# Window-attention scores on eight array tiles over four PSUM banks, turned probabilities in the score banks, attention output copied each superstep

**Trace summary.** The page is one execution under the profiler, slowest core; times in us unless marked ns, Lnnn a source line. Parts: engine busy times, 40 slices in busy tenths (PEclk is TensorE's granted clock), DMA queues, the critical chain, the costliest instruction groups (busy, mean ns, idle before and its releaser), DMA issues.

```text
span 963.6 us, 28648 instructions; the slowest of 8 cores (956.9 to 963.6 us)
## 1 busy us (share of the span) xinstructions
PE 898.6 (93%) x10813; PEld 610.7 (63%) x10813; DVE 646.4 (67%) x2229; ACT 602.8 (63%) x1987; POOL 333.2 (35%) x244
## 2 busy tenths in 40 slices
PE   1989889999999999999999999999999999999987
PEld 1666656666665756676665656676766666666654
DVE  5565388656866688655776778856776766666653
ACT  4272386657667577566577768575676756666663
POOL 4140033367422022366732012354842103333332
PEclk9999899999999999999999999999999999999998
DMA  8113212130241322211213142302023040321211
GB/s 183 35 37 79 48 34 56 41 78 15 49 81 45 69 62 65 56 36 49 56 39 79 42 91 61 65 2 55 23 41 75 16 95 26 69 72 46 64 45 29
DMA packets 58863, 53.16 MB, mean 55 GB/s; under 512 B 10196, under 2 KB 55960, under 8 KB 58728
## 3 DMA queue, kind: packets, MB, share of 16 engines
q1 hardware_dynamic: 57380, 50.64, 23.1%
q10 hardware_dynamic: 1348, 0.71, 0.4%
HBM read 31.11 MB, written 20.28 MB: 53 GB/s over the span
## 4 chain that ended last, share of the span: by engine, by line
PE 73%; DVE 10%; ACT 6%; issue 6%; POOL 3%; DMA 1%; SPq 0%; POOLq 0%; ACTq 0%; DVEq 0%
PE bank L1354 13%; PE bank L1235 10%; PE bank L1340 10%; PE bank L1164 9%; PE bank L1187 8%; PE bank L1317 7%; PE bank L1172 7%; PE bank L1293 3%; ACT sq L686 2%; ACT prob L651 2%; DVE msc L830 2%; DVE prob L1093 2%; POOL prob L615 1%; PE bank L1262 1%; DVE psums L1000 1%
## 5 line engine op out<-in xcount | busy, mean ns | idle before, releaser
L651 ACT ACTIVATE prob<-msc,nmx 128x196 f32<-128x196 f32 x588 | 263.2, 450 | 21.3 <-DVE nmx L830 11.9
L615 POOL TENSOR_TENSOR prob<-prob,rden 128x784 f32<-128x784 f32 x85 | 126.9, 1493 | 372.8 <-DVE rden L1088 372.8
L660 ACT ACTIVATE probT<-bank 112x512 f32<-112x512 f32 x211 | 125.1, 593 | 192.8 <-PE bank L1354 192.5
L830 DVE CUSTOM_DVE_ANT_0 msc<-bank,bmask 128x196 f32<-128x196 f32 x588 | 177.0, 356 | 63.7 <-PE bank L1340 61.0
L1354 PE MATMUL bank<-id_s,prob 128*112 128x128 f32 x1176 | 182.2, 280 | 17.4 <-POOL prob L615 9.9
L1354 PEld LDWEIGHTS bank<-id_s,prob 128*112 128x112 f32 x1176 | 126.6, 133 | 74.2 <-issue 43.7
L583 POOL TENSOR_TENSOR nrm<-nrm,nhalf 112x16 f32<-112x16 f32 x46 | 134.3, 2932 | 61.3 <-DVE nrm L1017 61.3
L1164 PE MATMUL bank<-xband,qk_s 96*128 96x448 f32 x336 | 139.6, 541 | 0.3 <-DVE kpad L913 0.3
L1340 PE MATMUL bank<-kpad,qwin 32*64 32x196 f32 x2352 | 132.9, 337 | 1.1 <-DVE kpad L906 0.8
L1235 PE MATMUL bank<-wq,xtok 97*112 97x288 f32 x448 | 121.1, 409 | 3.5 <-ACT qwin L705 1.6
L651 ACT ACTIVATION_READ_ACCUMULATOR prob<-msc,nmx 128x1 f32 x588 | 112.6, 191 | 0.0
(11 more groups left out here) (141 smaller groups left out, 1076.7 us busy)
## 6 DMA issues: line engine op xcount, KB each, us to landing
vring<-value_map SPq DMA_DIRECT2D x256, 73.5 KB
value_map<-vst SPq DMA_DIRECT2D x56, 168.0 KB
out<-xbuf SPq DMA_DIRECT2D x56, 168.0 KB, 2.0
xbuf<-in_x SPq DMA_DIRECT2D x12, 672.0 KB, 6.0
xbuf<-in_x SPq DMA_DIRECT2D x4, 336.0 KB, 7.5
mask_scratch<-in_table SPq DMA_DIRECT2D x48, 1.5 KB
wq<-in_w1t ACTq DMA_DIRECT2D x2, 192.0 KB
mask_scratch<-bmask SPq DMA_DIRECT2D x1, 294.0 KB
```

The lines of the kernel that those rows point to most:

```text
L615: nc.gpsimd.tensor_tensor(four, four, rden[:, k % 2, :, None].broadcast_to([128, 4, NK]), ALU.mult)\
L651: last = nc.scalar.activation(prob[:, n % PROBS, j, 0:NK], msc[:, n % SCORED, j, :], ACT.Exp, bias=nmx[:, n % SCORED, j:j + 1], scale=-1.0 ...
L660: nc.scalar.activation(probT[:, d % 2, 0:m], turned_bank(img, d)[0:KA, 0:m], ACT.Copy).then_inc(s_trs[d % 2].sem, 1)
L830: last = nc.vector.tensor_tensor_reduce(out=msc[:, n % SCORED, j, :], in0=psS[j][:, NK * (n % 2):NK * (n % 2) + NK], in1=bmask[:, pair, :] ...
```

**Timings so far.**

- median, us: 963.03
- span of the profiled execution, us: 963.6 (slowest of 8 cores; 956.9 to 963.6)
- granted TensorE clock, die 0, die 1: 0.994, 0.991
- TensorE matmul busy: 898.6 us, 93%, 10813 records
- TensorE weight loads busy: 610.7 us, 63%
- VectorE busy: 646.4 us, 67%
- ScalarE busy: 602.8 us, 63%
- GpSimd busy: 333.2 us, 35%
- chain that ended last: TensorE 73%, VectorE 10%, ScalarE 6%, issue 6%, GpSimd 3%
- value projection, L1172: 448 records of 192 columns, 85.6 us busy

**Reference program.**

```python
def _L1_conv_ref(x, qkv_w, qkv_b, proj_w, proj_b, bias_table):
    heads, win, dh, p = 6, 7, 32, 3
    qkv = einsum('bcyx,oc->boyx', x, qkv_w) + qkv_b
    q, k, v = split(qkv)
    q = (q * dh ** -0.5).reshape(B, heads, dh, H, W)
    kp, vp = (padded by 3 on each side, per head)
    attn = stack([einsum('bhdyx,bhdyx->bhyx', q, kp[:, :, :, dy:dy+H, dx:dx+W]) for dy, dx in the 49 offsets], axis=2)
    attn = softmax(attn + bias_table, axis=2)
    out = sum over the 49 offsets of attn[:, :, i] * vp[:, :, :, dy:dy+H, dx:dx+W]
    return einsum('bcyx,oc->boyx', out.reshape(B, C, H, W), proj_w) + proj_b

x = x + layer0(group_norm(x)); x = x + _L1_conv_ref(group_norm(x), ...)
```

**Modification.** The scores of the second duo of a superstep swap the two column groups (`e ^ d % 2`), so the two duos use eight tiles, and each unit of a superstep writes its own bank: four banks in place of two. The mask gets a second copy with its halves swapped, and the attention reads the swapped columns. The separate turn bank and the turns as jobs go: the turned probabilities lie in the first two score banks. So before the scores TensorE waits until both turned duos of the superstep before are copied, and before each turn it waits for the maxima that free the bank. Both turns stand together, ahead of the jobs. The attention output of a superstep lies in 128 columns of one bank and is copied by ScalarE every superstep, where before it was copied twice a band. The output projection has three matmuls in place of two, the pair of 448 columns for heads 4 and 5 becoming one for the even and one for the odd windows. Keys of both halves lie in one padded tile with shared frames, and query windows of pair 2 in half the space.

```diff
@@ -152,7 +154,6 @@
 
     jobs = {g: [] for g in range(-SS, SS * B + ATTEND + 3)}
 
-    alone = {g: [("turn",) + divmod(2 * (g - TURN) + 1, STEPS)] for g in range(TURN, SS * B + TURN)}
     cluster = [cluster_jobs(img) for img in range(B)]
     attention = [attention_jobs(img) for img in range(B)]
...
@@ -167,8 +168,6 @@
         if g >= 0 and len(jobs[g]) > 1 and jobs[g][0][0] == "tok" and jobs[g][1][0] != "tok":
 
             jobs[g][0:2] = jobs[g][1::-1]
-        if not jobs[g] or jobs[g][0][0] in ("mean", "sums", "shift"):
-            jobs[g] = alone.get(g, []) + jobs[g]
     return jobs
 
 
@@ -176,7 +175,7 @@
 END = max(JOBS) + 1
 BY = {"qk": ("act", "dve", "dve"), "v": "act", "proj": "dve", "shift": "dve", "mean": "dve", "centres": "dve",
       "spread": "dve", "pixels": "dve", "feat": "act", "tok": "dve", "sums": "dve", "simT": "dve", "sumsT": "dve",
-      "agg": "dve", "gout": "dve", "out0": "dve", "turn": "turned"}
+      "agg": "dve", "gout": "dve", "out0": "dve"}
 
 
...
@@ -243,8 +242,8 @@
 
         xbuf = [sb(f"xbuf{n}", [HC + 1, 2, NPIX]) for n in range(2)]
         xband = sb("xband", [HC + 1, 2, 2, BAND])
-        kpad = sb("kpad", [128, 2, WP * WP])
-        qwin = sb("qwin", [128, 3, 2, NBAND, QB * QB])
+        kpad = sb("kpad", [128, KROWS * KROW + QB * (NBAND - 1)])
+        qwin = sb("qwin", [128, 3, NBAND + (NBAND + 1) // 2, QB * QB])
         vring = sb("vring", [KA, VRING, NBAND, PAIRS * VW])
         vst = sb("vst", [TOK, 2, BAND // TOK, PAIRS * VW])
...
@@ -254,8 +253,8 @@
         den = sb("den", [128, 2, 4])
         rden = sb("rden", [128, 2, 4])
 
-        ochan = sb("ochan", [128, 2, BAND])
-        bmask = sb("bmask", [128, PAIRS, NK])
+        ochan = sb("ochan", [128, 3, BAND])
+        bmask = sb("bmask", [128, 2, PAIRS, NK])
 
 
...
@@ -304,7 +304,7 @@
 
         bank = [ctx.enter_context(nc.psum_tensor(f"bank{i}", [128, 512], F32)) for i in range(8)]
 
-        psS, psT, psO, psX = bank[0:2], bank[2], bank[3:5], bank[5:8]
+        psS, psO, psX = bank[0:4], bank[4], bank[5:8]
 
         def rows(a, w=W):
...
         s_tr = Signal("probabilities_turned", STEPS)
         s_trs = [Signal(f"turned_probabilities_copied_{n}", SS) for n in range(2)]
-        s_av = Signal("attention_ready", 2 * NBAND)
-        s_on = Signal("attention_copied", 3 * NBAND)
-
-        def turned_bank(img, d):
-            return psX[INDEX["turn", img, d] % 3] if ("turn", img, d) in INDEX else psT
+        s_av = Signal("attention_ready", SS)
+        s_on = Signal("attention_copied", SS)
+
+        def slot(img, d):
+
+            b, c, pair = DUOS[d][0]
+            return ((NBAND * img + b) % 2, c) if pair < 2 else (2, 4 * (b % 2) + c // 2)
+
+        def slots(lo, hi, part, n, k):
+
+            return ochan[lo:hi, part, :].rearrange("p (r n c) -> p n r c", n=NBAND, c=QB)[:, n:n + k]
 
         def probabilities(k):
...
@@ -386,6 +393,15 @@
         s_job = Signal("side_jobs_filled")
         s_emp = {e: Signal(f"side_jobs_emptied_by_{e}") for e in ("act", "dve")}
         s_two = Signal("queries_of_pair_2_copied", NBAND)
+
+        def key_rows(lo, hi, half, row, n, col, w):
+
+            first = ((PAD + H) * half + row) * KROW + col
+            return kpad[lo:hi, first:first + n * KROW].rearrange("p (r c) -> p r c", c=KROW)[:, :, 0:w]
+
+        def window(c, pair):
+
+            return c if pair < 2 else NBAND + c // 2
 
         def place(u):
...
@@ -657,27 +676,31 @@
             def copy_turned(img, d):
                 m = 256 * len(DUOS[d])
                 act.wait_ge(s_tr.sem, s_tr.at(img, d + 1))
-                nc.scalar.activation(probT[:, d % 2, 0:m], turned_bank(img, d)[0:KA, 0:m], ACT.Copy).then_inc(s_trs[d % 2].sem, 1)
-
-            def copy_attention(img, d):
-
-                was = NBAND * img + (LAST_FOUR.index(d) if d in LAST_FOUR else LAST_TWO.index(d)) - 1
-                if was >= 0:
-                    act.wait_ge(s_job.sem, INDEX["proj", was // NBAND, was % NBAND, 1] + 1)
-                if d in LAST_FOUR:
-                    b = LAST_FOUR.index(d)
-                    act.wait_ge(s_av.sem, s_av.at(img, 2 * b + 1))
-                    nc.scalar.activation(ochan[:, 0, :].rearrange("p (r n c) -> p n r c", n=NBAND, c=QB),
-                                         psO[0][:, 0:BAND].rearrange("p (n r c) -> p n r c", n=NBAND, c=QB),
-                                         ACT.Copy).then_inc(s_on.sem, 1)
-                    return
-                b = LAST_TWO.index(d)
-                act.wait_ge(s_av.sem, s_av.at(img, 2 * b + 2))
-                for e in range(2):
-                    q = slice((b + e) % 2, None, 2)
-                    dst = ochan[0:64, 1, :].rearrange("p (r n c) -> p n r c", n=NBAND, c=QB)[:, q]
-                    src = psO[1][64 * e:64 * e + 64, 0:BAND].rearrange("p (n r c) -> p n r c", n=NBAND, c=QB)[:, q]
-                    nc.scalar.activation(dst, src, ACT.Copy).then_inc(s_on.sem, 1)
+                nc.scalar.activation(probT[:, d % 2, 0:m], psS[d % 2][0:KA, 0:m], ACT.Copy).then_inc(s_trs[d % 2].sem, 1)
+
+            def copy_attention(img, step):
+
+                two = (2 * step, 2 * step + 1)
+                act.wait_ge(s_av.sem, s_av.at(img, step + 1))
+                for d in two:
+                    b = DUOS[d][0][0]
+
+                    was = NBAND * img + b - 2
+                    if d == FIRST[b] and was >= 0:
+                        act.wait_ge(s_job.sem, INDEX["proj", was // NBAND, was % NBAND, 1] + 1)
+                    if d == LAST_FOUR[b] + 1 and was >= -1:
+                        act.wait_ge(s_job.sem, INDEX["proj", (was + 1) // NBAND, (was + 1) % NBAND, 1] + 1)
+                (part, n), (part1, n1) = slot(img, two[0]), slot(img, two[1])
+                if part == part1 and n1 == n + 1 and len(DUOS[two[1]]) == 2:
+                    last = nc.scalar.activation(slots(0, 128, part, n, 2), psO[:, 0:128].rearrange("p (n r c) -> p n r c", n=2, c=QB),
+                                                ACT.Copy)
+                else:
+                    for d in two:
+                        p = 64 * len(DUOS[d])
+                        last = nc.scalar.activation(slots(0, p, *slot(img, d), 1)[:, 0],
+                                                    psO[0:p, 64 * (d % 2):64 * (d % 2) + 64].rearrange("p (r c) -> p r c", c=QB),
+                                                    ACT.Copy)
+                last.then_inc(s_on.sem, 1)
 
             def squares(img, done, pieces):
...
@@ -748,9 +773,8 @@
                 for img, d in now[0:1]:
                     exponent(img, d, 0)
                     exponent(img, d, 1)
-                for img, d in duos(g - ATTEND):
-                    if d in LAST_FOUR or d in LAST_TWO:
-                        copy_attention(img, d)
+                if duos(g - ATTEND):
+                    copy_attention(*divmod(g - ATTEND, SS))
                 if lay:
                     for part, (lo, hi) in enumerate(PARTS):
...
@@ -828,14 +852,16 @@
                     dve.wait_ge(s_exp.sem, n - SCORED + 1)
                 for j, (_, _, pair) in enumerate(DUOS[d]):
                     last = nc.vector.tensor_tensor_reduce(
-                        out=msc[:, n % SCORED, j, :], in0=psS[j][:, NK * (n % 2):NK * (n % 2) + NK], in1=bmask[:, pair, :],
+                        out=msc[:, n % SCORED, j, :], in0=psS[2 * (n % 2) + j][:, 0:NK], in1=bmask[:, n % 2, pair, :],
                         scale=-1.0, scalar=3.0e38, op0=ALU.add, op1=ALU.min, accum_out=nmx[:, n % SCORED, j:j + 1])
+                    if n % 2 == 0 and j == 0:
+                        last.then_inc(s_max0.sem, 1)
                 last.then_inc(s_max.sem, 1)
 
             def copy_turned(img, d):
                 m = 256 * len(DUOS[d])
                 dve.wait_ge(s_tr.sem, s_tr.at(img, d + 1))
-                nc.vector.tensor_copy(probT[:, d % 2, 0:m], turned_bank(img, d)[0:KA, 0:m]).then_inc(s_trs[d % 2].sem, 1)
+                nc.vector.tensor_copy(probT[:, d % 2, 0:m], psS[d % 2][0:KA, 0:m]).then_inc(s_trs[d % 2].sem, 1)
 
             def shift(img, g):
...
@@ -1072,10 +1096,7 @@
                     for img, d in second:
                         copy_turned(img, d)
 
-                by_itself = [job for job in JOBS[g] if job[0] == "turn"]
-                if by_itself:
-
-                    copy_second()
+                copy_second()
                 urgent = [job for job in JOBS[g] if job[0] == "mean" and job[2] == 1 or job[0] == "shift" and job[2] == 0]
                 for job in urgent:
                     empty(job)
@@ -1103,13 +1124,8 @@
                 own = [job for job in JOBS[g] if emptier(job) == "dve" and job not in urgent]
 
                 early = [job for job in own if job == JOBS[g][0]]
-                if early and early[0][0] == "qk" and early[0][3] == 2:
-                    empty(early[0], copy_second)
-                else:
-                    for job in early:
```

(119 more changed lines are left out.)

18 lines of the change are left out of this document (9 added, 9 removed).

**Effect.** Run time went up by 4.6%.

| | before | after |
|---|---|---|
| median, us | 962.94 | 1006.93 |
| ratio, 95% interval | | 1.0456 [1.0437, 1.0476] |
| span of the profiled execution, us | 963.6 | 1002.8 |
| TensorE matmul busy, us | 898.6 | 885.3 |
| TensorE idle (span less busy), us | 65.0 | 117.5 |

A forecast was written before the change was run, and what follows sets the result against it. The prediction took TensorE, busy for 93% of the span, to bound the kernel. Its sum was 963 - 35 + 3 + 10 = 941 us, put at 939 us as the turns standing together may save a little more; range 918 to 964 us.

The forecast's parts named there:

- Step 1: Score matmuls on TensorE: eight tiles make the weight loads the limit, saving 0.24 us a superstep, 35 us over 147.
- Step 2: Output projection on TensorE: a third matmul for the same columns costs some 0.03 us a split, 3 us over 112 records.
- Step 3: First turn of a superstep waits for VectorE's first maximum: 0.5 us in a fifth of 147 supersteps, 15 us.
- The 5 us taken off for waits on the single turn bank: Turns on TensorE: waits on the single turn bank go, some 5 us less, set against 15 us of new waits.
- a way to a slower kernel: First turns: VectorE late by 0.6 us in nearly every superstep costs 88 us against 35, some 1010 us; slower 0.10.
- Step 4: TensorE's granted clock: the prediction has no term for it.

**Why the prediction was wrong.**

The prediction said 939 us (918 to 964) and faster; measured were 1006.9 us, 4.6% slower than 962.9 us.

**The main cause.** The turned probabilities share two banks with the scores, so TensorE may not turn before VectorE has taken the maxima of the same superstep. Put alone into the kernel before, that wait makes it 1006.8 us instead of 963.7 us, a loss of 43 us. With the turns of the changed kernel back in a bank of their own, borrowed from the jobs, so that they wait for no maximum, the kernel takes 981.4 us against 1005.3 us of the kernel before with as few job banks, so the rest of the change gains. Before, TensorE could turn while VectorE was still up to 2 us behind with other work (2.1 us was the longest wait with the wait put in alone); the new wait makes every such delay TensorE's own. The sizes in the changed kernel, each from a trace or a run, add up: 43.6 us less for the scores, 58.6 us more for VectorE and 29 us more for the granted clock that fell make 1007 us out of 963 us.

**Step 1, the scores on eight tiles.** The prediction took 0.24 us less a superstep, 35 us, from the weight loads' pace and from the fold sums that stream into four column groups. Measured: 0.54 us instead of 0.82 us from the first score load to the first attention load, and 90.5 us instead of 132.9 us of TensorE for all scores. The saving was right and a little low. The mechanism given for it was not: the weight loads were to become the limit at 0.58 us, but they are in after 0.23 us, and the attention loads start 0.30 us after that. The Trainium skill, "TensorEngine Tiling (Array Packing)", Available Configurations and Key Properties, lists eight tiles of 32 rows by 64 columns in which weight loads and matmuls can run in parallel; the trace agrees, with 16 loads in 0.23 us where four tiles took 0.54 us.

**Step 2, the projection.** Three matmuls in place of two were put at 3 us. With overlaps between groups counted once, the projection holds TensorE for 94.9 us, against 96.3 us before, and one job takes 1.68 us instead of 1.67 us. The term was too high, and too small to matter.

**Step 3, the tie to VectorE: the step that failed.** The mechanism, a first turn that has to wait for the first maximum of its own superstep, was named. Its term was 15 us, a fifth of the 147 supersteps at 0.5 us each, and measured were 57.7 us in 51 waits, 1.13 us each, up to 2.3 us: a third of the supersteps, and twice the length. One late superstep had been read, with 0.6 us. The argmax of the clustering layer, the reductions over the next image and the two-part copy of the keys of heads 4 and 5 hold VectorE up for longer, at the same supersteps of one image after another (2.26 us at 286.65, 525.54 and 764.47 us). The 5 us taken off for waits on the single turn bank were not gained either: the scores now wait for the copies out of the shared banks, and TensorE's idle time before them grew from 1.1 to 10.1 us. The prediction also named a way to a slower kernel, a delay of 0.6 us in nearly every superstep and 1010 us, at a chance of 0.10 for slower. The time came out so by luck: the waits were fewer and longer, and the clock did the rest.

**Step 4, missing from the sum: the clock.** The granted clock of the changed kernel fell from 0.99 to 0.957, to 0.74 in the 20 us that follow a wait of 2.05 us and hold one of 2.26 us, where before had 1.00; of the two levels, 2.4 and 1.2 GHz, TensorE spent more time at the lower. With transposes that nobody reads put into those waits, and every wait for VectorE kept, the clock was 0.990 and the kernel took 978.1 us, so the lost clock is worth 29 us of the changed kernel's time. The Trainium skill, "TensorE: Matmul & The Clock Gate", HAM oscillation, tells of a kernel whose bursts of matmuls wait some 3 to 5 us for DMA in between, that the clock falls in the wait and the next burst starts at the low rate. The trace agrees in kind, with shorter waits: those for the maxima are of 2.3 us at most, and the fold sums behind one of them took 4.73 us instead of 2.49 us.

**Why the saving of step 1 is not seen.** Under the tie, going back from eight tiles to four costs 47 us of score time and only 6 us of the kernel (1012.9 us with four tiles against 1006.9 us with eight). Where VectorE is late it sets when the turns begin, so earlier scores only lengthen the wait, by 16 us, and the longer waits take more of the clock, 0.98 down to 0.957.

**What stays open.** The kernel with filled waits is 15 us slower than the kernel before. The time for which VectorE holds TensorE up, less what the scores save, is 15 us too, but no run takes these 15 us apart: the waits of the scores for the copies, and what it is worth that the two turns stand together, were not measured by themselves. Why the wait alone cost so little clock in the kernel before (0.978 and 0.986, with 40.9 us of waits) and so much in the changed one (0.957, with 57.7 us) is not shown either. Turning into the unused columns of the score banks would need no further bank; it was not tried, since the Trainium skill, "PSUM — Partial Sum Buffer", PSUM bank collisions raise a hardware error, calls simultaneous access of two engines to one bank and the same 32 partitions an error even in different columns. No run here shows that.

**What to carry to other kernels.**

When a change lets two uses share a buffer, look for every consumer of the one that the other must now wait for, and list how late that consumer is in each stage of the trace, not in one step: the wait of two lines alone cost 43 us here, as much as the eight tiles saved on the scores. A faster stage ahead of such a wait gains little: 47 us of saved matmul time were worth 6 us. Add to each forecast of new waits on a busy TensorE the clock that they take away, and measure it by filling the waits with matmuls that serve nothing. And where a group of instructions is split in two, compare the time with overlaps counted once: the two groups of the projection added up to 7.7 us more, and took no longer.

**What the runs showed of the hardware.**

- Waits of 0.2 to 2.3 us, 57.7 us in all in a kernel of 1003 us, took the granted clock from 0.99 to 0.957, and fold sums behind one of them took 4.73 us instead of 2.49 us. Float32 transposes of the identity that fill the waits brought it back to 0.990 and the time down by 29 us.
- Sixteen score records on eight tiles of 32 by 64 over four banks have their weights loaded in 0.23 us, against 0.54 us on four tiles, and hold TensorE for 0.54 us. On four tiles the loads had looked like the next limit; on eight they are done 0.30 us before the attention loads start.
